# Joined query, key and attention products, whole-row loads, a held warm-up and a new order in a four-layer graph kernel

**Profile.** The page is one execution under the profiler, slowest core; times in us unless marked ns, Lnnn a source line. Parts: engine busy times, 40 slices in busy tenths (PEclk is TensorE's granted clock), DMA queues, the critical chain, the costliest instruction groups (busy, mean ns, idle before and its releaser), DMA issues.

```text
span 148.2 us, 4235 instructions; the slowest of 8 cores (144.8 to 148.3 us)
## 1 busy us (share of the span) xinstructions
PE 135.0 (91%) x1632; PEld 126.4 (85%) x1632; DVE 110.1 (74%) x299; ACT 101.9 (69%) x340; POOL 60.3 (41%) x100
## 2 busy tenths in 40 slices
PE   5979999999999999999899999999999998949900
PEld 5969999899999999999899999999899997938800
DVE  4060054697679799998988779766889999997883
ACT  3337889979796497729696799987964973931310
POOL 1305139899980396517330806360029030030300
PEclk9986999999999999999999999999999999995985
DMA  2999983000000000000000000000000001002012
GB/s 70 192 287 301 322 249 76 4 2 7 0 4 0 4 0 0 2 4 0 4 0 0 2 4 0 0 0 4 4 0 2 4 0 75 0 0 73 4 57 85
DMA packets 4244, 6.84 MB, mean 46 GB/s; under 512 B 512, under 2 KB 3072, under 8 KB 4096
## 3 DMA queue, kind: packets, MB, share of 16 engines
q1 hardware_dynamic: 4080, 6.56, 15.3%
q10 hardware_dynamic: 144, 0.02, 0.1%
HBM read 5.52 MB, written 1.05 MB: 44 GB/s over the span
## 4 chain that ended last, share of the span: by engine, by line
PE 68%; DVE 25%; ACT 3%; issue 2%; POOL 0%; DVEq 0%; POOLq 0%
PE psum L702 56%; PE psum L705 12%; DVE pT L555 4%; DVE negmax L543 3%; DVE stats L605 2%; DVE row L638 2%; DVE row L630 2%; DVE row L626 1%; DVE inverseT L571 1%; DVE outT L573 1%; ACT w L473 1%; DVE rsquare L617 1%; DVE mv L608 1%; DVE rsquare L615 1%; DVE rstd L619 1%
## 5 line engine op out<-in xcount | busy, mean ns | idle before, releaser
L458 ACT ACTIVATE expS<-psum,negmax 128x128 f32<-128x128 f32 x128 | 36.1, 393 | 6.3 <-DVE negmax L543 6.3
L331 POOL TENSOR_TENSOR loT<-xT,hiT 128x256 fp32r<-128x256 f32 x24 | 17.7, 750 | 33.0 <-ACT hiT L410 32.8
L543 DVE TENSOR_REDUCE negmax<-psum 128x4 f32<-128x512 f32 x32 | 20.6, 683 | 9.9 <-PE psum L702 9.7
L555 DVE SCALAR_TENSOR_TENSOR pT<-adjT,psum 128x512 f32<-128x512 f32 x32 | 21.2, 682 | 5.7 <-PE psum L705 5.6
L705 PE MATMUL psum<-ident,expS 128*128 128x128 f32 x128 | 18.5, 277 | 0.0
L384 POOL TENSOR_TENSOR loT<-outT,hiT 128x256 fp32r<-128x256 f32 x8 | 5.8, 738 | 31.0 <-ACT hiT L499 31.0
L705 PEld LDWEIGHTS psum<-ident,expS 128*128 128x128 f32 x128 | 14.2, 140 | 1.3 <-issue 0.4
L702 PE MATMUL psum<-pT,v 128*32 128x128 f32 x256 | 11.0, 294 | 2.4 <-DVE pT L555 2.4
L410 ACT ACTIVATE hiT<-xT 128x256 fp32r<-128x256 f32 x24 | 9.6, 427 | 5.0 <-DMA xT<-xT_in 3.8
L702 PE MATMUL psum<-pT,picks 128*32 128x128 f32 x256 | 10.8, 291 | 0.0
L425 ACT ACTIVATE qT<-psum,columns 128x256 f32<-128x256 f32 x16 | 8.0, 499 | 3.9 <-PE psum L702 3.8
(11 more groups left out here) (176 smaller groups left out, 397.1 us busy)
## 6 DMA issues: line engine op xcount, KB each, us to landing
xT<-xT_in SPq DMA_DIRECT2D x4, 256.0 KB, 7.9
w<-w_in SPq DMA_DIRECT2D x2, 512.0 KB, 7.4
w<-w_in SPq DMA_DIRECT2D x1, 1024.0 KB, 10.7
w<-w_in SPq DMA_DIRECT2D x1, 769.0 KB, 9.3
out<-row SPq DMA_DIRECT2D x3, 256.0 KB, 2.5
adjT<-adjT_in SPq DMA_DIRECT2D x4, 128.0 KB, 7.8
adj<-adj_in SPq DMA_DIRECT2D x4, 128.0 KB, 7.7
w<-w_in SPq DMA_DIRECT2D x1, 258.0 KB, 5.1
```

Source lines behind the costliest of these rows:

```text
L331: start(eng.tensor_tensor(loT[q][:, n], xT[q][:, n], hiT[q][:, n].bitcast(fp32), ALU.subtract))\
L458: last = start(act(expS[:, t % EXPS, m, :], tiles[:, n, m // G, m % G, :], ACT.Exp, bias=negmax[:, n, m:m + 1]))
L543: start(eng.reduce_max(negmax[:, n, :], tiles[:, n].rearrange("p c g j -> p (c g) j"), axis=AX.X, negate=True)).then_inc(done[kind], 1)
L555: start(eng.scalar_tensor_tensor(out=pT[:, t % OUTS].rearrange("p c g i -> p c (g i)"), in0=merged(adjT[q][:, :, :]), scalar=least, in1=ps ...
```

**Starting point.**

- Time, median of 3 runs: 150.7 us (150.17 to 151.34)
- Time of the profiled execution: 149.85 us
- Its span on the slowest core: 148.2 us
- Cores: 144.8 to 148.3 us, granted clock 0.960 to 0.987
- PE / DVE / ACT / POOL busy: 135.0 / 110.1 / 101.9 / 60.3 us
- Chain that ended last: PE 68%, DVE 25%, ACT 3%
- Value products, row-sum products of the attention: 256 instructions each
- Six passes of a projection of 256 columns in the chain: 0.72 us
- PE busy from 140 to 148 us: 0.60 us
- PE waits in mid-tail: 1.94 us before 133.05 us, for DVE pT

**Computes.**

```python
# 0: attention with 8 heads of 32, edge bias, residual
scores = Q_h K_h^T / sqrt(32) + (a_i + c_j + b_g + log(adj + 1e-9))
x = x + softmax(scores) V
# 1: attention with one head of 256 and mask, then layer norm
x = layernorm(x + masked_softmax(q k^T / 16) x Wc)
# 2: additive attention (leaky), residual
x = x + softmax(leaky(q_i + k_j + (1 - adj) * -1e9)) fc(x)
# 3: attention with 8 heads of 32, output projection, layer norm
out = softmax(Q_h K_h^T / sqrt(32) + log(max(adj, 1e-8))) V
x = layernorm(x + out Wo^T + bo)
```

**Modification.** In the first layer the queries and keys of groups 2 and 3 come from one projection of 512 columns each. Row sums (sum) and values (val) are steps of their own, as are the inverse of the sums (inv) and the division (div); they cover both graphs of a group, except for group 3 in the last layer. The first weights are three tensors, and each load reads whole rows. The warm-up has 9 products, and one more that waits for the load of the value weights stands before the first value product. All steps have new places in the list.

```diff
-WARM_UP = 12
+WARM_UP = 9
+FILL = [1, 2, 2, 2]
...
-    p_scale.0.0 a_hi.0.0 a_hi.0.1 s_vec.0.1@1 a_lo.0.1 s_vecout.0.1 s_vec.0.3@1 w0_hi.0.0 w0_hi.0.1 s_vecout.0.3
-    w0_lo.0.0 w0_lo.0.1 a_lo.0.0 a_V.0.0@2 w0_hi.0.2 a_V.0.1@3 a_hi.1.1 w0_lo.0.2 a_Q.0.1@1 a_hi.1.0 a_vout.0.1
-    a_lo.1.0 a_qout.0.1 a_lo.1.1 a_vout.0.0 a_Q.0.0@0 a_K.0.0@3 a_Q.1.0@2 a_qout.0.0 a_split.0.0 a_kout.0.0 a_qout.1.0
-    a_K.0.1@1 a_rows.0.0@3 a_kout.0.1 a_hi.2.0 a_rowsout.0.0 a_V.1.0@0 A_score.0.0 A_score.0.1 A_max.0.2 a_K.1.1@2
-    a_hi.2.1 a_vout.1.0 A_exp.0.2 a_lo.2.1 a_lo.2.0 a_V.1.1@0 A_max.0.3 a_kout.1.1 a_Q.2.1@1 A_turn.0.2@3 a_vout.1.1
...
-    C_mul.2.3 C_score.3.0 C_score.3.1 C_out.2.1@3 C_max.3.0 C_max.3.1 C_max.3.2 C_max.3.3 C_exp.3.0 C_out.2.0@0
-    C_exp.3.3 C_exp.3.2 C_div.2.0 c_O.1.0@1 C_div.2.1 C_turn.3.0@0 c_V.3.0@2 C_turn.3.2@3 C_exp.3.1 c_ohi.2.1
-    c_vout.3.0 C_mul.3.0 c_stats.1.0 c_guess.1.0 c_ohi.2.0 C_turn.3.3@0 C_mul.3.2 c_olo.2.0 C_turn.3.1@2 C_mul.3.3
-    c_centre.1.0 C_mul.3.1 C_out.3.1@1 c_zn.1.0 c_olo.2.1 C_div.3.1 C_out.3.0@0 c_ohi.3.1 C_div.3.0 c_olo.3.1
-    c_ohi.3.0 c_O.2.0@3 c_olo.3.0 c_O.3.1@2 c_stats.2.0 c_guess.2.0 c_stats.3.1 c_guess.3.1 c_O.3.0@0 c_centre.2.0
-    c_stats.3.0 c_zn.2.0 c_centre.3.1 c_guess.3.0 c_centre.3.0 c_zn.3.1 c_zn.3.0""".split()
...
+    s_vec.0.1@0 a_hi.0.1 a_hi.0.0 w0_hi.0.0 a_lo.0.0 a_lo.0.1 s_vec.0.3@3 w0_lo.0.0 w0_hi.0.1 s_vecout.0.3
+    s_fill.0.0@1 a_V.0.0@1 w0_lo.0.1 a_vout.0.0 w0_hi.0.2 p_scale.0.0 a_V.0.1@2 a_Q.0.1@3 a_vout.0.1 a_qout.0.1
+    a_hi.1.0 w0_lo.0.2 a_Q.0.0@1 a_split.0.0 a_K.0.0@2 s_vecout.0.1 a_rows.0.0@3 a_qout.0.0 a_K.0.1@1 a_hi.1.1
+    a_rowsout.0.0 a_lo.1.0 a_lo.1.1 a_Q.1.1@0 a_V.1.1@3 a_kout.0.0 a_kout.0.1 A_score.0.0 A_score.0.1 a_hi.2.1
+    a_hi.2.0 a_qout.1.1 a_V.1.0@2 a_vout.1.1 w_hi.0.0 a_hi.3.0 a_hi.3.1 A_max.0.0 a_K.1.0@3 a_K.1.1@1 a_vout.1.0
...
+    C_exp.3.1 C_turn.3.2@1 c_guess.1.0 c_vout.2.0 C_exp.3.3 C_turn.3.0@0 C_mul.3.2 C_mul.3.0 C_val.2.0@3 C_turn.3.3@2
+    C_div.2.0 C_turn.3.1@1 c_V.3.0@0 c_ohi.2.1 C_mul.3.3 C_mul.3.1 C_sum.3.1@2 C_sum.3.0@1 c_zn.1.0 c_ohi.2.0
+    c_olo.2.1 c_olo.2.0 C_inv.3.1 C_inv.3.0 c_O.2.0@3 c_vout.3.0 c_stats.2.0 C_val.3.0@2 C_div.3.0 c_ohi.3.0
+    C_val.3.1@1 c_centre.2.0 c_guess.2.0 c_olo.3.0 c_O.3.0@0 C_div.3.1 c_ohi.3.1 c_olo.3.1 c_zn.2.0 c_stats.3.0
+    c_guess.3.0 c_O.3.1@2 c_stats.3.1 c_guess.3.1 c_centre.3.0 c_centre.3.1 c_zn.3.0 c_zn.3.1""".split()
...
-        w0 = sb("w0", [P, C, 3 * D + 2])
+        W0v, W0q, W0k = sb("w0v", [P, C, D + 2]), sb("w0q", [P, C, D]), sb("w0k", [P, C, D])
...
-        hiT, loT = per_group("hiT", [P, C, G, P], fp32r), per_group("loT", [P, C, G, P], fp32r)
+        hiT_all, loT_all = (sb(name, [P, GROUPS, C, G, P], fp32r) for name in ("hiT", "loT"))
+        qT_all, kT_all, tT_all = (sb(name, [P, GROUPS, C, G, P]) for name in ("qT", "kT", "tT"))
+        hiT, loT, qT, kT, tT = ([whole[:, q] for q in range(GROUPS)]
+                                for whole in (hiT_all, loT_all, qT_all, kT_all, tT_all))
...
+        def groups_of(kind, q):
+
+            joined = q < LAST and (kind, q + 1, 0) not in plan.rank
+            return range(q, q + 2) if joined else range(q, q + 1)
+
+        def joined_T(whole, kind, q, n):
+
+            groups = groups_of(kind, q)
+            return whole[:, groups[0]:groups[-1] + 1, n].rearrange("p q g i -> p q (g i)")
+
+        def joined_ps(ps, kind, q):
+
+            count = len(groups_of(kind, q))
+            return ps[:, 0:count * G * P].rearrange("p (q m) -> p q m", q=count)
...
+        def products_of(st, q, n):
+
+            return graphs_of(q, n) if st == "C" else list(range(G))
+
+        def unit_of(st, q, g):
+
+            return g if st == "C" and q == LAST else 0
+
+        def out_of(st, q, g):
+
+            at = products_of(st, q, g).index(g)
+            return outT[:, out_turn(st, q, g), at * C * P:(at + 1) * C * P].rearrange("p (c i) -> p c i", c=C)
...
-            load(xT[0][:, :, :, :], xT_in[:, :, part(0), :], xT_loaded[0])
-            load(w0[:, :, 2 * D:3 * D + 2], w0_in[:, :, 2 * D:3 * D + 2], w0_loaded["V"])
-            load(w0[:, :, 0:2 * D], w0_in[:, :, 0:2 * D], w0_loaded["QK"])
-            load(xT[1][:, :, :, :], xT_in[:, :, part(1), :], xT_loaded[1])
+            load(xT[0][:, :, :, :], xT_in[0], xT_loaded[0])
+            load(W0v[:, :, :], w0v_in, w0_loaded["V"])
+            load(W0q[:, :, :], w0q_in, w0_loaded["Q"])
+            load(W0k[:, :, :], w0k_in, w0_loaded["K"])
+            load(xT[1][:, :, :, :], xT_in[1], xT_loaded[1])
             load(adjT[0][:, :, :], adjT_in[:, part(0), :], adjT_loaded[0])
+            load(xT[2][:, :, :, :], xT_in[2], xT_loaded[2])
             load(w1[:, :, :], w1_in, w1_loaded)
-            load(xT[2][:, :, :, :], xT_in[:, :, part(2), :], xT_loaded[2])
+            load(xT[3][:, :, :, :], xT_in[3], xT_loaded[3])
             load(adjT[1][:, :, :], adjT_in[:, part(1), :], adjT_loaded[1])
             load(adj[0][:, :, :], adj_in[:, part(0), :], adj_loaded[0])
-            load(xT[3][:, :, :, :], xT_in[:, :, part(3), :], xT_loaded[3])
...
-                    start(act(qT[q][:, n], by_graph(ps_of[f"{kind[0]}_Q", q, n]), ACT.Identity,
+                    start(act(joined_T(qT_all, kind, q, n), joined_ps(ps_of[f"{kind[0]}_Q", q, n], kind, q), ACT.Identity,
                               bias=col("b0q" if kind[0] == "a" else "b3q", n))).then_inc(done[kind], 1)
...
+                elif kind in ("A_inv", "C_inv"):
+                    st = kind[0]
+                    at = plan.turn("inv", st, q, n)
+                    turn, count = at % 2, len(products_of(st, q, n))
+                    if at >= 2:
+                        st_, q_, n_ = plan.rings["inv"][at - 2]
+                        for g in products_of(st_, q_, n_):
+                            gate.wait_ge(*end_of("A_res" if st_ == "A" else "c_olo", q_, g))
+                    gate.wait_ge(*end_of(f"{st}_sum", q, n))
+                    sums = turned[:, turn, 0:count * P]
+                    link(start(eng.transpose(sums, ps_of[f"{st}_sum", q, n][:, 0:count * P])))
+                    picked = sums.rearrange("p (g b a) -> p g b a", b=R, a=HD)[:, :, :, 0:C]
+                    ones_over = inverse[:, turn, 0:count * C * R]
+                    link(start(eng.reciprocal(ones_over.rearrange("p (g c b) -> p g b c", c=C, b=R), picked)))
+                    start(eng.transpose(inverseT[:, turn, 0:count * C * P].rearrange("p (b a) -> p b a", a=HD),
+                                        ones_over.unsqueeze(2).broadcast_to([P, count * C * R, HD])))\
+                        .then_inc(done[kind], 1)
                 elif kind in ("A_div", "C_div"):
                     st = kind[0]
-                    turn = out_turn(st, q, n)
-                    ps = ps_of[f"{st}_out", q, n]
-                    at = plan.turn("div", st, q, n)
-                    if at >= 2:
-                        st_, q_, n_ = plan.rings["div"][at - 2]
-                        gate.wait_ge(*end_of("A_res" if st_ == "A" else "c_olo", q_, n_))
-                    gate.wait_ge(*end_of(f"{st}_out", q, n))
-                    link(start(eng.transpose(turned[:, turn, :], ps[:, C * P:(C + 1) * P])))
-                    picked = turned[:, turn, :].rearrange("p (b a) -> p b a", a=32)[:, :, 0:C]
-                    link(start(eng.reciprocal(inverse[:, turn, :].rearrange("p (c b) -> p b c", c=C), picked)))
-                    link(start(eng.transpose(inverseT[:, turn, :].rearrange("p (b a) -> p b a", a=32),
-                                             inverse[:, turn, :].unsqueeze(2).broadcast_to([P, C * 4, 32]))))
-                    start(eng.tensor_tensor(outT[:, turn, :], ps[:, 0:C * P], inverseT[:, turn, :], ALU.mult))\
-                        .then_inc(done[kind], 1)
+                    turn, width = out_turn(st, q, n), len(products_of(st, q, n)) * C * P
+                    gate.wait_ge(*end_of(f"{st}_inv", q, n))
+                    gate.wait_ge(*end_of(f"{st}_val", q, n))
+                    start(eng.tensor_tensor(outT[:, turn, 0:width], ps_of[f"{st}_val", q, n][:, 0:width],
+                                            inverseT[:, turn, 0:width], ALU.mult)).then_inc(done[kind], 1)
...
-            def project_T(ps, w, c, src, needs):
+            def project_T(kind, q, c, w, needs):
                 for i, j in PASSES:
                     needs(i, j)
                     for k in range(C):
-                        last = mm(ps[:, 0:G * P], w[i][:, k, c * P:(c + 1) * P], flat(src[j][:, k]),
+                        last = mm(joined_ps(ps_of[kind, q, c], kind, q), w[i][:, k, c * P:(c + 1) * P],
+                                  joined_T((hiT_all, loT_all)[j], kind, q, k),
...
+                elif kind in ("A_sum", "C_sum", "A_val", "C_val"):
+                    st, graphs = kind[0], products_of(kind[0], q, n)
+                    if kind[2:] == "sum":
+                        gate.wait_ge(picks_made, 1)
```

(148 more changed lines are left out.)

65 lines of the change are left out of this document (15 added, 50 removed).

**Predicted.** The prediction took TensorE as the limit through most of the span, with VectorE the limit in places. Its terms, 0.3 + 0.6 + 0.7 + 1.3 + 0.8 = 3.7 us, gave 147.0 us, range 144.7 to 149.3 us.

**Effect.** Change in run time: -3.7%.

| | before | after |
|---|---|---|
| Time, median | 150.81 us (150.17 to 151.34) | 145.42 us (145.31 to 145.43) |
| Ratio, with its 95% interval | | 0.963 (0.9595 to 0.9663) |
| Time of the profiled execution | 149.85 us | 145.31 us |
| Span of the slowest core | 148.3 us (core 2) | 143.8 us (core 3) |
| PE busy | 135.0 us | 132.9 us |

The account below looks back on a forecast made before the run.

Parts of the forecast that it names:

- the joined products: Four joined projections of 512 columns save about 0.08 us each, 0.3 us in all; joined row sums cost the same.
- the work moved out of the tail: Tail: group 2's statistics and centring go ahead of group 3's output projection instead of behind the last product, for 1.3 us.
- the start: First value product: its weights' low half is prepared ahead of the scalars' sums on VectorE, worth 0.6 us.
- the held product: Before 11 us: it bridges part of TensorE's idle time ahead of the half-clock stretch, counted at 0.7 us.
- the last term: Inverse beside value products, joined divisions sparing VectorE about 0.5 us, shorter wait perhaps lifting the 134 to 138 us clock: 0.8 us.
- The strongest way to slower: Shorter warm-up keeps the clock low (1.5 us lost), longer joined steps open some 3 us of middle waits: 151.6 us; slower, 0.06.

**Why the prediction was right, and where it was wrong.**

The forecast was 147.0 us, the kernel takes 145.42 us: the direction was right and the gain of 5.4 us larger than the 3.7 forecast. Of its five terms the joined products and the work moved out of the tail have a mechanism that the runs show; the start lacks its larger part, the held product with its shorter warm-up has the wrong sign, and what the last term holds was not taken apart.

**The main cause** is the order of the steps, at the start together with whole-row loads. Step by step: with joined sums, values and divisions and whole-row loads alone, in the list of before, the kernel took 149.66 us (the kernel before 150.16 us beside it, 150.81 beside the changed one); with nearly the first 17 steps and the warm-up of the new list as well 147.96; with the whole new list 145.42. So the start brings 1.7 us and the order behind it 2.5. In the traces the median core reaches its first scores at 13.65 us instead of 16.45, which is most of its gain. The loads matter only with that start: in the old list they are part of 0.5 us, while the whole change with slices of rows takes 147.66 us, 2.2 us more.

**Joined products bring little: right.** The forecast read from starts 0.44 us apart that row sums already ran at their column rate, and gave the wide projections 0.3 us. With both put back to narrow products the kernel took 145.33 us, no longer than with wide ones; in the traces the stretch from the first scores to the last grew from 102.96 to 103.17 us. So the 0.3 us was 0.2: two instructions of 512 columns take 0.46 us, two of 256 take 0.24.

**The start: a term was missing.** The forecast gave 0.6 us to preparing the low half of the value weights ahead of the scalars' sums, and had no term for the loads, which were worth 2.2 us (147.66 us with slices of rows). W0v_hi starts at 5.81 us instead of 7.32 on the slowest cores, and over the eight cores of the changed kernel at a median of 4.79 against 7.17 with slices. An issue takes 0.4 us instead of 0.63 and the value weights land a median of 3.3 instead of 5.4 us after theirs. By the Trainium skill, DMA: Bandwidth & Descriptors, section "Why small descriptors are slow (HBM only)", each packet has a fixed overhead of about 3 cycles beside its 32-byte beats; an estimate from that for packets of 1 and 2 KB is an overhead of 9% and 4%. The trace agrees in direction only, as 2.1 us of 5.4 is 39%. Why whole rows land so much sooner is not shown. That the start as a whole came near its forecast is luck: 0.6 + 0.7 us were forecast and 1.39 us lie ahead of the first scores on the slowest cores, because the missing gain of the loads met a loss of 1.1 us by the short warm-up.

**The held product for 0.7 us of clock: wrong.** The forecast counted on the product that waits for the value weights to keep TensorE at work through idle time, so that its clock would be low for less time. The weights had landed before TensorE came to it (their high half starts at 5.81 us, the held product at 7.25), so it held nothing, and with 9 warm-up products the three slowest cores still pass the value products at half rate (two of 258 columns in 0.43 us instead of 0.24) until 10 or 11 us. With 12 products and none held no core did, and the kernel took 144.33 us. The granted clock of those windows reads 1.00 all the same; by the Trainium skill, TensorE: Matmul & The Clock Gate, section "Seeing it yourself", recorded clock events have been seen to be unreliable, and the trace agrees with its 0.43 us beside a clock of 1.00.

**The tail, 1.3 us for group 2's statistics: mechanism right, size off.** The forecast moved group 2's statistics, centring and scaling ahead of the end of the products and counted their whole time as gained. With them put back the kernel took 146.06 us, so they alone bring 0.6: behind the start of the last product group stand 1.29 us less, but that group then starts 0.6 us later, as VectorE does the moved work ahead of the divisions that the last products need. The step forgot what the moved work delays. It also misread one line: in the kernel before the statistics at 138.78 us stand ahead of the last product group (140.12 us), and only the centring and scaling behind it.

**0.8 us for the inverse beside the values, cheaper divisions and a shorter wait: too small, and its parts are not separated.** Two of the eight cores of the profiled execution before fell to half clock at 133 to 136 us, and they set its end. Core 2 with the fall, then core 0 without it:

```profile
133.05 1.05 PE L702 MATMUL psum<-pT,v 128*32 128x128 f32 x16 [1.94 <-DVE pT L555]
133.86 1.10 PE L702 MATMUL psum<-pT,picks 128*32 128x128 f32 x16
...
132.48 0.64 PE L702 MATMUL psum<-pT,v 128*32 128x128 f32 x16 [1.93 <-DVE pT L555]
132.94 0.62 PE L702 MATMUL psum<-pT,picks 128*32 128x128 f32 x16
```

They took 123.38 us from the first scores to the last product group, a core without the fall 121.83. That fall alone cost 1.55 us. In the one of seven executions of the kernel before, beside the later runs, in which no core had a mean clock under 0.970 the time was 149.13 us, against 149.89 to 150.69 in the others. In the changed kernel's executions no core is under a mean clock of 0.985, against 0.960 and 0.961 on those two. Whether the shorter wait is what spares them is not shown: all eight cores had waited 1.93 to 1.95 us and six did not fall, and in the old list with joined steps a wait of 1.79 us was followed by products at full rate. The joined steps by themselves did not shorten the rest: in the old list the median core took 122.7 us from the first scores to the last product group with them, and 121.9 before. The wait of 1.94 us for group 3's last factors is gone, but three of 0.9 to 1.0 us have come, so that TensorE's waits (without the first) sum to 2.9 us after 3.6.

**The strongest way to slower did not come,** though one half of it was there: the short warm-up does cost, 1.1 us. Longer joined steps opened no wait of 3 us in the middle; the longest is 1.0 us. The forecast put this way at 151.6 us, where 147.0 + 1.5 + 3 is 151.5, and it left in the 0.7 us for the held product, which cannot be had if the clock stays low.

**What to carry to other kernels.**

A load that comes earlier is worth what the next steps make of it: look at what stands ahead of its first user on each engine. When products already run four at a time at the rate of their columns, wider ones bring next to nothing (0.2 us here). Work moved out of the tail is worth its time less what it delays where it lands (0.6 of 1.3 us here). On eight cores read every core: the slowest is set by whichever met the low clock, and a change that only spares the unlucky cores moves the metric.

**What was not expected of the hardware.**

- Low clock shows in two ways. In the kernel before the granted clock reads 0.50 at 11 to 12 us; in the changed kernel it reads 1.00 from 8 to 10 us while pairs of products take 0.43 us instead of 0.24. The distance between starts tells more than the clock's record.
- Three more warm-up products (24 instead of 18 instructions) and no held one made the kernel faster by 1.1 us, though its first value product starts 0.5 us later. Why the eight cores of one execution leave the half rate at times between 5 and 11 us is not shown.
- A wait of 1.9 us ahead of the last values, the same on all eight cores, was followed by half clock on two of them (mean clock 0.96); with a wait of 1.8 us, in the old list with joined steps, no core of ten executions had a mean under 0.969. What decides it stays open.
- Loads of whole rows (2 KB) issue in 0.4 instead of 0.63 us each, and the value weights land a median of 3.3 us after their issue instead of 5.4.
